# Where the projections of a causal attention stand between its heads

### Which function is being tuned?

```python
x = L0_attn_x                                   # (4, 512, 512) float32
xn = _layernorm(x)
x = x + _L0_attn_ref(xn, ...) + _L0_ffn_ref(xn, ...)   # grouped attention; mixture of 8 experts, top 2
xn = _layernorm(x)
x = x + _L1_attn_ref(xn, w_qkv, w_out) + _L1_ffn_ref(xn, w_fc, w_proj)

def _L1_attn_ref(x, w_qkv, w_out):              # 4 batches, 16 heads of 32
    qkv = (x @ w_qkv).reshape(b, s, 3, HEADS, HEAD_DIM)
    q, k, v = (qkv[:, :, 0], qkv[:, :, 1], qkv[:, :, 2])
    q = q / scale
    scores = jnp.einsum('bqhd,bkhd->bhqk', q, k)
    scores = jnp.where(causal_mask[None, None], scores, NEG)
    attn = jax.nn.softmax(scores, axis=-1)
    out = jnp.einsum('bhqk,bkhd->bqhd', attn, v).reshape(b, s, HIDDEN)
    return out @ w_out
```

### Which lines change?

The table is written anew. q and k of most groups and v of the next batch stand in place A, one to a step, the outputs of a batch in A of the four steps 4 to 7 of the next; only three steps of a batch keep a projection in C (two in the first batch). The transposes `back` go from A to B, and place D is gone. ScalarE does its part of C ahead of the exponentials, and that of A behind the first `pt_hi`; VectorE does `pt_lo` of an earlier head ahead of the maxima where a job in C came before, and its part of A behind `pt_lo`. The load of `x2t` is issued ahead of the last k's move out, and the first strips of a batch's v are cut one head later.

```diff
--- before.py
+++ after.py
@@ -1813,27 +1813,28 @@
         LAST = NH + 6
         SLOT = {}
         for g in range(GROUPS):
-            if g:
-                SLOT[(4 * g - 4, "C")] = ("q", g, 0)
-                SLOT[(4 * g - 3, "C")] = ("k", g, 0)
             SLOT[(4 * g + 4, "B")] = ("rows", 2 * g, 0)
             SLOT[(4 * g + 6, "B")] = ("rows", 2 * g + 1, 0)
-            SLOT[(4 * g + 7, "A")] = ("back", g, 0)
+            SLOT[(4 * g + 7, "B")] = ("back", g, 0)
+        QK = [((-4, "A"), (-3, "A")), ((0, "A"), (1, "C")), ((3, "A"), (3, "C")), ((8, "A"), (9, "A"))]
+        V = [(-2, "A"), (-1, "A"), (0, "C"), (1, "A")]
         for b in range(BATCH):
-            end_ = 16 * b + 19
-            last_ = b == BATCH - 1
-            for t, at in enumerate(((end_, "C"), (end_ + 1, "A"), (end_ + 1, "C") if last_ else (end_ + 2, "A"),
-                                    (end_ + 2, "A") if last_ else (end_ + 3, "A"))):
-                SLOT[at] = ("out", b, t)
+            r0 = PER * HPG * b
+            out_at = [(4, "A"), (5, "A"), (6, "A"), (7, "A")] if b + 1 < BATCH else [(3, "C"), (4, "A"), (4, "C"), (5, "A")]
+            for t, (r, place) in enumerate(out_at):
+                SLOT[(r0 + PER * HPG + r, place)] = ("out", b, t)
+            for n, pair in enumerate(QK):
+                for w, (r, place) in zip("qk", pair):
+                    if r0 + r >= 0:
+                        SLOT[(r0 + r, place)] = (w, PER * b + n, 0)
             if b:
-                for t, at in enumerate(((-4, "A"), (-3, "A"), (-2, "C"), (-1, "A"))):
-                    spot = (16 * b + at[0], at[1])
-                    SLOT[spot if spot not in SLOT else (spot[0], "D")] = ("v", b, t)
+                for t, (r, place) in enumerate(V):
+                    SLOT[(r0 + r, place)] = ("v", b, t)
         number = {}
         for job in LEAD:
             number[job] = len(number)
         for s in range(LAST):
-            for place in "ABCD":
+            for place in "ABC":
                 if (s, place) in SLOT:
                     number[SLOT[(s, place)]] = len(number)
 
@@ -1855,7 +1856,7 @@
 
         def strips_at(s):
             g, j = divmod(s, HPG)
-            if j == 0 and g % PER == 0 and 0 < g < GROUPS:
+            if j == 1 and g % PER == 0 and 0 < g < GROUPS:
                 return g
             if j == 2 and (g + 1) % PER and g + 1 < GROUPS:
                 return g + 1
@@ -1901,10 +1902,10 @@
             def handle(job):
                 what, g, t = job
                 if what in "qk":
-                    move(what, g)
                     if what == "k" and g % PER == PER - 1 and g + 1 < GROUPS:
                         made(eng, job)
                         load_xt(eng, g // PER + 1)
+                    move(what, g)
                 elif what == "out":
                     n = RT * g + t
                     freed(eng, job)
@@ -1985,17 +1986,19 @@
                         eng.wait_ge(t_done, 2 * (s - 1))
                     if s % HPG == 0 and s >= 2 * HPG:
                         eng.wait_ge(rinv_done, s // 2 - 2)
+                job_at(s - 1, "C")
+                if s < NH:
                     exponent(s, 3)
                     exponent(s, 2)
                     exponent(s, 0)
-                job_at(s - 1, "C")
-                job_at(s, "A")
                 if 0 <= s - 1 < NH:
                     t_hi(s - 1, 0)
+                job_at(s, "A")
                 if s < NH:
                     exponent(s, 1)
                 if 0 <= s - 1 < NH:
                     t_hi(s - 1, 1)
+                job_at(s, "B")
                 if strips_at(s) is not None:
                     strip_hi(strips_at(s))
 
@@ -2069,19 +2072,21 @@
                 v_copy(("v", 0, t))
             strip_lo(0)
             for s in range(LAST):
+                late = (s - 1, "C") in SLOT
+                if late and 0 <= s - 2 < NH:
+                    t_lo(s - 2, 1)
                 if s < NH:
                     maximum(s, 3)
                     maximum(s, 2)
                     maximum(s, 0)
+                if not late and 0 <= s - 2 < NH:
+                    t_lo(s - 2, 1)
                 job_at(s - 1, "C")
-                job_at(s - 1, "D")
-                if 0 <= s - 2 < NH:
-                    t_lo(s - 2, 1)
-                job_at(s, "A")
                 if s < NH:
                     maximum(s, 1)
                 if 0 <= s - 1 < NH:
                     t_lo(s - 1, 0)
+                job_at(s, "A")
                 job_at(s, "B")
                 if strips_at(s) is not None:
                     strip_lo(strips_at(s))
@@ -2195,7 +2200,6 @@
                     eng.wait_ge(tl_done, 2 * m + 2)
                     values(m, (1, 3, 2)).then_inc(pv_done, 1)
                 job_at(s, "C")
-                job_at(s, "D")
 
         return dict(sp=sp, pool=pool, act=act, dve=dve, pe=pe)
 
```

### Where does the old version spend its time?

How to read it: one execution, slowest core, us unless ns; L and a number is a source line. 1 busy time by engine, 2 the same in 40 slices (tenths; PEclk the granted TensorE clock), 3 DMA queues, 4 the chain that set the end, 5 groups by cost and what they waited for, 6 DMA issues and landing times.

```text
span 1712.3 us, 25443 instructions
## 1 busy us (share of the span) xinstructions
PE 1506.1 (88%) x9236; PEld 1305.9 (76%) x9236; DVE 982.5 (57%) x1427; ACT 784.2 (46%) x1380; POOL 317.3 (19%) x341
## 2 busy tenths in 40 slices
PE   5789898899999999999996889968778887978987
PEld 4667697799999999999995667756666666756765
DVE  6677355476666666566654555424545545655564
ACT  3366354344444443544443444524535544544463
POOL 7605310463445330000001221000000000000000
PEclk9989899899999999999998999987889989989999
DMA  6825488576665766566653444333332432432431
GB/s 204 254 66 167 146 281 292 189 234 228 233 230 201 243 229 206 200 228 214 206 198 111 148 172 171 123 98 92 92 112 68 117 125 79 124 117 74 114 108 37
DMA packets 169019, 279.67 MB, mean 163 GB/s; under 512 B 10737, under 2 KB 94193, under 8 KB 166898
## 3 DMA queue, kind: packets, MB, share of 16 engines
q1 hardware_dynamic: 153954, 235.19, 42.8%
q0 software_dynamic: 9552, 33.04, 5.6%
q10 hardware_dynamic: 5440, 10.49, 1.6%
HBM read 218.38 MB, written 60.29 MB: 163 GB/s over the span
## 4 chain that ended last, share of the span: by engine, by line
PE 63%; DVE 14%; DMA 8%; ACT 8%; issue 5%; SPq 1%; POOL 0%; ACTq 0%; DVEq 0%; POOLq 0%
PE up L1442 24%; PE y_ps L1459 12%; PE pj_l L2123 9%; PE t_ps_l L2147 3%; PE o_ps_l L2156 3%; DVE nmax_l L2024 3%; ACT p_l L1950 3%; DMA x<-r_d 2%; DVE pt_lo_l L2029 2%; PE mlp_ps L1753 2%; PE hid_ps L1737 2%; PE pj_l L989 2%; DMA w_raw<-in_L_ffn_w 2%; DMA x2t_lo<-xt_lo 2%; DVE w_lo L1371 2%
## 5 line engine op out<-in xcount | busy, mean ns | idle before, releaser
L1442 PE MATMUL up<-xs_hi,w_hi 128*128 128x256 f32 x1280 | 359.8, 281 | 10.6 <-DVE w_lo L1371 7.7
L1442 PE MATMUL up<-xs_lo,w_hi 128*128 128x256 f32 x1280 | 358.6, 280 | 0.0
L1442 PE MATMUL up<-xs_hi,w_lo 128*128 128x256 f32 x1280 | 358.5, 280 | 0.0
L1371 DVE TENSOR_TENSOR w_lo<-w_raw,w_hi 128x3072 fp32r<-128x3072 f32 x80 | 271.3, 3392 | 121.7 <-ACT w_hi L1315 121.1
L1442 PEld LDWEIGHTS up<-xs_hi,w_hi 128*128 128x128 f32 x1280 | 242.2, 189 | 17.8 <-DVE w_lo L1371 10.3
L1442 PEld LDWEIGHTS up<-xs_lo,w_hi 128*128 128x128 f32 x1280 | 242.0, 189 | 2.8
L1442 PEld LDWEIGHTS up<-xs_hi,w_lo 128*128 128x128 f32 x1280 | 242.0, 189 | 0.0
L1950 ACT ACTIVATE p_l<-s_ps_l,nmax_l 128x512 f32<-128x512 f32 (+3 forms) x256 | 132.9, 525 | 224.4 <-DVE nmax_l L2024 217.6
L1315 ACT CAST w_hi<-w_raw 128x3072 fp32r<-128x3072 f32 x80 | 221.5, 2769 | 29.9 <-DMA w_raw<-in_L_ffn_w 16.5
L2024 DVE TENSOR_REDUCE nmax_l<-s_ps_l 128x1 f32<-128x512 f32 (+3 forms) x256 | 113.7, 483 | 147.0 <-PE s_ps_l L2140 146.7
L2147 PE MATMUL t_ps_l<-ident,p_l 128*128 128x128 f32 x640 | 101.8, 294 | 61.0 <-DVE pt_lo_l L2029 60.9
(11 more groups left out here) (302 smaller groups left out, 2979.0 us busy)
## 6 DMA issues: line engine op xcount, KB each, us to landing
w_raw<-in_L_ffn_w SPq DMA_DIRECT2D x240, 512.0 KB, 5.2
q_stack<-q_moved SPq DMA_DIRECT2D x60, 256.0 KB, 4.2
k_stack<-k_moved SPq DMA_DIRECT2D x60, 256.0 KB, 4.2
q_moved<-q_hi_lo SPq DMA_DIRECT2D x20, 512.0 KB, 2.6
k_moved<-k_hi_lo SPq DMA_DIRECT2D x20, 512.0 KB, 2.6
y_d<-y_rows ACTq DMA_DIRECT2D x20, 512.0 KB, 3.4
xin<-in_L_attn_x SPq DMA_DIRECT2D x4, 1024.0 KB, 6.5
xn_d<-xin SPq DMA_DIRECT2D x4, 1024.0 KB, 4.7
```

The costliest lines, as they stand in the source:

```text
L1371: eng.tensor_tensor(wlo[s][:], raw[:, r, :], whi[s][:].bitcast(F32), ALU.subtract).then_inc(wlo_done, 1)
L1442: last = eng.matmul(up_ps[q][n][:, j * SLOTS:(j + 1) * SLOTS], w[s][:, at], v[:, k, :], start=(step == 0), stop=(step == 3 * KC - 1))
```

### What were the times without the change?

| | us |
|---|---|
| median of 3 runs | 1719.1 (1715.98 to 1722.13) |
| the profiled execution | 1714.37 |
| its span | 1712.3 |
| PE busy | 1506.1 (88%) |
| DVE busy | 982.5 (57%) |
| ACT busy | 784.2 (46%) |
| mean granted TensorE clock | 0.943 |
| PE busy in the 135 us from 1300 to 1435, in the last stage | 114.03 |

### What happened to the run time?

Change in run time: -5.8%.

The changed kernel takes 1618.7 us (1613.0 to 1623.07, 4 runs) where the kernel before, on the same chip, takes 1717.65: the ratio is 0.9418, with a 95% interval from 0.938 to 0.9456. That is 99 us less.

A forecast was written before the change was run, and what follows sets the result against it. The prediction took TensorE's path to bound the last stage and summed savings of 70 - 4 + 6 + 12 - 9 + 7, about 82 us, to a forecast of 1638 us, 8 in 10 between 1618 and 1668.

The forecast's parts named there:

- the main term: Last stage: TensorE waits 60.9 us for pt_lo, 47 times, after projections at the end of a head; shorter heads save about 70 us.
- 28 heads: Last stage: heads that no longer have a projection at the end shrink by 2.49 us each, about 70 us.
- the wait for the next batch's input: Last stage: xt load starts ahead of k's move and one projection earlier, so most of the 12.5 us goes.
- the 8.7 us ahead of scores: Last stage: k of the third group is made two heads earlier, taking most of the scores' wait for stacks.
- Both prices per head: Last stage: 9.36 us with a projection at the end, 6.87 us with its only projection behind the first scores.
- one chain: Head end: maxima, exponentials, q or k copy, pt_hi and pt_lo run while TensorE idles; 2.7 us of matmuls cover them.
- the order within VectorE and ScalarE: In the 11 heads that keep a projection at the end, copies leave the chain, some 6 us.
- the stack behind the load: k's move and stack queue behind the xt load of 9.02 us: a new wait of about 3 us at three heads.
- The way to a slower kernel: k's late stack and claims of two banks cost 2 us in each of 45 heads, about 1727 us; chance slower 0.02.
- the bank claims: Crowded heads with two projections: claims of the two banks may lose part of the gain, mainly heads 0, 1 and 3.

### Why the direction was right and the size came out low

The forecast was 1638 us, within 1618 to 1668, and the chance of faster 0.96. Measured were 1618.7 us, at the range's lower edge; the ratio 0.9418 times 1717.65 gives 1617.7, just below it. The saving was forecast at 82 us and is 99.

**The main cause.** In the kernel before, a projection of 2.7 us at the end of a head kept the next scores back. VectorE's queue then held a `pt_lo` (the low half of an earlier head's transposed exponentials), ready long before it started (6.4 and 6.7 us in two heads), behind the maxima of the late scores and behind a q or k copy that itself waited for ScalarE; TensorE's transposes waited for that `pt_lo`, 60.9 us in 47 waits, of which the twenty long ones took 2.5 us each. After the change it is 2.9 us. With the projections moved and ScalarE and VectorE in their old order the kernel took 1627.7 us, 92 us less than before; with only the order on ScalarE and VectorE changed, 1656.65, 63 us less; with both, 99 us less. Moving that one `pt_lo` alone gave 50 us.

**Right: where the time lay.** The forecast read the 60.9 us as the main term and counted 28 heads that lose a stall. With 16 of these projections moved and nothing else, the kernel took 1663.82 us, 56 us less. Two smaller terms came as forecast: the wait for the next batch's input, 12.5 us before, is gone, and the 8.7 us ahead of scores that the forecast put down to late stacks have become 0.5, the new waits behind the load aside.

**The step that failed: 28 heads at 2.49 us, 70 us.** Moving 16 projections gave 3.5 us for each; in the profile 2.3 us of it are idle time and 1.3 us busy time of TensorE. At 3.5 us the 28 heads give 98 us instead of 70 (an estimate from that run). These 28 us are more than the 17 by which the saving was put too low; the new stack waits take part of them back. The three paragraphs below say what the 2.49 us had wrong.

**Left out: the clock.** Both prices per head, 9.36 us for one with a projection at its end and 6.87 us for one with its projection behind the first scores, came from stretches at 2.4 GHz. The stage spent 113.4 us at 1.2 GHz before and 46.2 us after, and TensorE was busy in them for 97.2 and 29.5 us; half of the difference is up to 34 us. Twelve matmuls took 2.73 us at full clock before, and 5.18 us behind the wait for the input, at a mean granted clock of 0.54. Most of these stretches, 17 of 23 before, began during or just behind a wait of TensorE of 2.4 to 2.5 us; after the change three of the seven that are left lie at the new stack waits. With the 16 projections moved, half of the fall in half-clock work, 20 us, is as much as TensorE's busy time fell.

**Mis-sized: the two prices and the heads they were put on.** The 6.87 us came from a single head that stood behind a k projection at the end of the head before, so that its scores were late too; after, the head with the same work takes 6.51 us, and heads with a projection behind the scores and no other job 6.05. The 9.36 us came from a pair of projections with a third between them, behind the scores, beside which TensorE waited only 0.38 us for `pt_lo`. A head with one projection and the full wait of 2.53 us took 9.35 us as well, so this price fits by luck. It was put on all 39 heads with a projection at the end, but the stall lies in the head behind. A head with q at its end and nothing ahead of its scores took 7.10 us. A head with no projection behind k's took 6.62 us before and 4.29 after, and the count gave it nothing. And heads behind v, which have no copy on ScalarE, stood 7.64 us apart. Two projections in the chain of the kernel before show the last:

```profile
1566.90 2.75 PE pj_l L2123 x12
...
1574.54 2.75 PE pj_l L2123 x12
```

**Wrong: what the wait consisted of.** The forecast said that maxima, exponentials, copy, `pt_hi` and `pt_lo` run one after another as one chain which matmuls have to cover. They do follow one another, but the `pt_lo` waited for is of the head before last, its `pt_hi` had long been done, and it depends on none of the rest: it stood behind them in VectorE's queue. So the order within VectorE and ScalarE was priced at some 6 us. Beside the new table that is near enough (1627.7 to 1618.7 us, 9 us, with overlapping intervals), but alone it is worth 63 us, where the forecast's reading, some 1 us in each of 26 heads, gave 20 to 40. With every projection left at the end of its head the `pt_lo` wait fell to 4.3 us.

**Right in kind, too small: the stack behind the load.** A wait of 3 us at three heads was forecast, and it is 6.2 to 7.5 us. The reason given is shown: with the load put behind k's move the wait for the move falls from 10.9 to 3.0 us in the first batch, and the three long waits go. All the same, having the load first costs little: with it behind, the stage is 5 us shorter in the profile (478.06 against 483.09), which is within the intervals of the times. The input of the next batch then comes 4.5 us late three times, and that takes back most of what the stack gives.

**Did not happen: the bank claims.** The way to a slower kernel was that the claims of the two PSUM banks hold up the crowded heads. The waits on a q copy that frees a bank are 1.5 us in all.

The terms cannot be added up to the last microsecond, as idle time and clock hang together; the account that does close is 57.1 us of idle time and 42.9 us of busy time of TensorE.

### What carries over to other kernels?

Before moving work to cover a stall, look at the operation that ends the wait: when was its input ready, and what stands ahead of it on its own engine? If it was ready long before (6.4 us here), a change of order on that engine gives much of the gain (here 50 us for one operation) and is in large part a substitute for the move, so the two gains must not be added (92 and 63 us alone, 99 together). Take the price of a stall from a head that has the wait, and look in which head the wait falls. Price a removed stall together with the stretch at half clock behind it, which was worth up to a third of the gain here, and do not put a large load ahead of a small transfer on the same queue without counting what waits for the small one.

### What was not expected of the hardware?

A move of 512 KB that landed with a wait of 2.3 us in the kernel before took 10.9 us behind a 2 MB load issued 1.6 us ahead of it. And the same 2560 TensorE instructions of the stage were busy for 477.3 us in one order and 434.5 us in the other, up to 34 of these 42.9 us through the granted clock, 0.90 against 0.95. With only 16 of the projections moved, half of the fall in half-clock work (97.2 to 57.2 us) accounts for nearly all of the 20.7 us of busy time saved.
